# The last stage of a two-layer block, computed in pairs of tiles between the steps of the recurrence

### What is the reference?

```python
# layer 1, attention: delta rule in chunks of 32 tokens, 4 heads of 64
for i in range(1, chunk):                      # T = (I - A)^-1, row by row
    A[..., i, :i] += einsum('...j,...jc->...c', A[..., i, :i], A[..., :i, :i])
u, w = T @ v, T @ kb
def step(S, (qi, ki, ui, wi, g)):              # one chunk after the other
    u_t = ui - wi @ S
    o_i = qi @ S + (qi @ ki.T * tril) @ u_t
    return g * S + ki.T @ u_t, o_i
o = rmsnorm(o, o_norm_w)                       # per head
x = x + ga * (o @ Wo + gate * frac)            # the gate * frac part is already in x
# layer 1, last stage: int8 linear with a scale per token
h = layernorm(x) * (1 + cb) + sb
x_scale = maximum(amax(abs(h)), 1e-6) / 127
x_q = clip(round(h / x_scale), -128, 127)
x = x + gb * ((x_q @ weight_q.T) * x_scale * weight_scale + bias)
```

### Which lines change?

`delta_rule` and `layer1_back` become one function, `recurrence`. A turn of it handles two tiles (a pair) of the recurrence, the head norms and Wo product of the pair before, the layer norm and quantisation of the pair before that, and the int8 product and store of the third pair before. The last stage's instructions stand between the recurrence's on every engine, and three more turns without recurrence follow at the end. The four products share one PSUM bank, `bank`; a product waits until the one before it there has been read. `bp` shares the bank of `mtp`. Operations of the last stage work on two tiles instead of four. The blocks A are loaded back inside the front, group by group, into the memory of weights that are no longer used (`w2`); the layout is one (tile, head) on each partition. TT is cleared in two halves on two engines, and the last stage's weights are loaded and prepared before the recurrence starts.

```diff
@@ layer1_front, queue of stores @@
                 for c in range(CT):
-                    sp.dma_start(a_dram[bass.ds(g, 1), c, :, :, :, :].rearrange("o j h i x -> (o i) (j h) x"),
+                    sp.dma_start(a_dram[g, :, c, :, :].rearrange("n i x -> i n x"),
                                  AB[C * c:C * c + C, :, :, :].rearrange("p j h x -> p (j h) x")).then_inc(xout[2], 16)
...
-            with sp.Fori(0, G - 1) as g:
-                sp.wait_ge(bod, BO(g, "cos2"))
-                sp.sem_inc(sheld, 1)
-                load(g + 1)
+            def gather(g):
+                n = J * HB
+                sp.wait_ge(xout[2], (16 * g + 32) * CT)
+                for c in range(CT):
+                    sp.dma_start(AF[n * g:n * g + n, c, :, :].rearrange("n i x -> n (i x)"),
+                                 a_dram[g, :, c, :, :].rearrange("n i x -> n (i x)")).then_inc(gathered, 16)
+            for g in range(G):
+                if g + 1 < G:
+                    sp.wait_ge(bod, BO(g, "cos2"))
+                    load(g + 1)
+                if g:
+                    gather(g - 1)
                 store(g)
-            store(G - 1)
+            gather(G - 1)
+            sp.wait_ge(gathered, 16 * CT * G)
...
@@ recurrence (before: delta_rule and layer1_back) @@
-        bp = ps("bp", [P, 512]); op = ps("op", [P, 2, 512]); rp = ps("rp", [P, 512])
-        qep = atp[:, 0, 2 * P:]
+        op = ps("op", [P, 2, 512]); rp = ps("rp", [P, 512]); bank = ps("bank", [P, 512])
+        bp, qep = mtp, atp[:, 0, 2 * P:]
+        turned = bank[:].rearrange("p (h n) -> p h n", h=EH)
+        rows = bank[:].rearrange("p (j c) -> p j c", j=U)
+        turned_b = bank[:].bitcast(BF16)[:, 0:EH * U * P].rearrange("p (h n) -> p h n", h=EH)
...
-            for c in range(CT):
-                sp.dma_start(rows_of(AF[c::CT, :, :, :]), a_dram[:, c, :, :, :, :].rearrange("g j h i x -> g j (h i x)"))\
-                    .then_inc(al, 16)
...
+            def send(n):
+                sp.wait_ge(v3, V3(n, "out"))
+                sp.sem_inc(sheld, 1)
+                sp.dma_start(out_v[:, bass.ds(n * U, U), :], y[:]).then_inc(out_sent, 16)
+
+            for i in range(3):
+                load_pair(i)
+            with sp.Fori(3, NU - 1) as i:
+                load_pair(i)
+                send(i - 3)
+            for n in range(NU - 4, NU):
+                send(n)
+            sp.wait_ge(out_sent, 16 * NU + 16)
...
@@ gpsimd @@
+            def turn(i, more, two, three):
+                if more:
+                    gi_of(2 * i + 2, 0)
+                if three:
+                    residual_and_bias(i - 3)
+                if more:
+                    gi_of(2 * i + 3, 1)
+                if two:
+                    modulate(i - 2)
...
@@ scalar @@
+            def turn(i, first, second, one, two):
+                if one:
+                    squares(i - 1)
+                if first:
+                    front_uw(2 * i + 1, 1)
+                if two:
+                    spread(i - 2)
+                if one:
+                    head_spread(i - 1)
+                if first:
+                    tail(2 * i, 0)
+                    front_b(2 * i + 1, 1)
+                if second:
+                    front_uw(2 * i + 2, 0)
+                if one:
+                    take_turned(i - 1)
+                if first:
+                    tail(2 * i + 1, 1)
+                if second:
+                    front_b(2 * i + 2, 0)
...
@@ vector @@
+            def turn(i, first, second, one, two, three):
+                if first:
+                    t_s(2 * i, 0, 0)
+                if two:
+                    residual(i - 2)
+                    statistics(i - 2)
+                if first:
+                    t_s(2 * i, 0, 1)
+                    f_at(2 * i + 1, 1)
+                if three:
+                    take_turned(i - 3)
+                if one:
+                    head_sums(i - 1)
+                if first:
+                    t_s(2 * i, 0, 2)
+                    f_mt(2 * i + 1, 1)
+                if two:
+                    spread_inverse(i - 2)
+                if one:
+                    head_spread_inverse(i - 1)
+                if first:
+                    t_s(2 * i, 0, 3)
+                    f_qe(2 * i + 1, 1)
+                if two:
+                    normalise(i - 2)
+                if first:
+                    t_s(2 * i + 1, 1, 0)
+                if one:
+                    head_norms(i - 1)
+                if three:
+                    output(i - 3)
+                if first:
+                    t_s(2 * i + 1, 1, 1)
+                if second:
+                    f_at(2 * i + 2, 0)
+                if first:
+                    t_s(2 * i + 1, 1, 2)
+                if second:
+                    f_mt(2 * i + 2, 0)
+                if two:
+                    largest(i - 2)
+                if second:
+                    t_s(2 * i + 1, 1, 3)
+                    f_qe(2 * i + 2, 0)
+                if two:
+                    quantise(i - 2)
...
@@ tensor @@
+            def turn_heads(n):
+                pe.wait_ge(v1, V1(n, "on"))
+                pe.wait_ge(v3, V3(n - 2, "y"))
+                for h in range(EH):
+                    for j in range(U):
+                        last = nc.tensor.transpose(turned[:, h, j * P:(j + 1) * P], on[:, j, h * P:(h + 1) * P],
+                                                   k["ident"][:])
+                last.then_inc(m1, 1)
...
+            def turn_quantised(n, residual_first):
+                pe.wait_ge(v2, V2(n, "q"))
+                if residual_first:
+                    pe.wait_ge(v1, V1(n + 1, "x3"))
...
+            def turn(i, first, second, one, two, three):
+                if first:
+                    t_rec(2 * i, 0, 0)
+                    f_uw(2 * i + 1, 1, i)
+                    f_at(2 * i + 1, 1)
+                if three:
+                    turn_quantised(i - 3, two)
+                if first:
+                    t_rec(2 * i, 0, 1)
+                    f_mt(2 * i + 1, 1)
+                if three:
+                    linear(i - 3)
+                if first:
+                    t_rec(2 * i, 0, 2)
+                    f_qe(2 * i + 1, 1)
+                    t_ob(2 * i, 0)
+                    t_rec(2 * i, 0, 3)
+                    t_out(2 * i, 0)
+                    f_b(2 * i + 1, 1)
+                    t_rec(2 * i + 1, 1, 0)
+                if second:
+                    f_uw(2 * i + 2, 0, i + 1)
+                    f_at(2 * i + 2, 0)
+                if first:
+                    t_rec(2 * i + 1, 1, 1)
+                if second:
+                    f_mt(2 * i + 2, 0)
+                if one:
+                    turn_heads(i - 1)
+                if first:
+                    t_rec(2 * i + 1, 1, 2)
+                if second:
+                    f_qe(2 * i + 2, 0)
+                if first:
+                    t_ob(2 * i + 1, 1)
+                if one:
+                    project(i - 1, 0)
+                if first:
+                    t_rec(2 * i + 1, 1, 3)
+                    t_out(2 * i + 1, 1)
+                if second:
+                    f_b(2 * i + 2, 0)
+                if one:
+                    project(i - 1, 1)
...
+            turn(0, True, True, False, False, False)
+            turn(1, True, True, True, False, False)
+            turn(2, True, True, True, True, False)
+            with pe.Fori(3, NU - 1) as i:
+                turn(i, True, True, True, True, True)
+            turn(NU - 1, True, False, True, True, True)
+            turn(NU, False, False, True, True, True)
+            turn(NU + 1, False, False, False, True, True)
+            turn(NU + 2, False, False, False, False, True)
...
@@ build @@
-    am = nc.dram_tensor("a_blocks", [G, CT, J, HB, C, C], F32, kind="Internal").ap()
-    tt = nc.dram_tensor("t_blocks", [T, CT * HB, C * C], F32, kind="Internal").ap()
+    am = nc.dram_tensor("a_blocks", [G, J * HB, CT, C, C], F32, kind="Internal").ap()
+    tt = nc.dram_tensor("t_blocks", [T, HB, CT, C * C], F32, kind="Internal").ap()
...
+        w2 = sb("l0out_w2", [P, EH, NEXP, E], F32)
+        AF = w2[:].rearrange("p h e (i x) -> p (h e i) x", x=C).rearrange("p (c i) x -> p c i x", c=CT)
...
-        delta_rule(nc, k, d, sem, gam, o_all, kn, vk, qk, am, tt)
-        layer1_back(nc, k, d, sem, x_res, o_all, out)
+        recurrence(nc, k, d, sem, x_res, gam, AF, o_all, kn, vk, qk, tt, out)
```

More of the change, by code:

```diff
@@ L1704, in _, with recurrence @@
             turn(G + 1, 1, False, False, True)
-def delta_rule(nc, k, d, sem, gam, o_all, kn_dram, vk_dram, qk_dram, a_dram, tt_dram):
+MAGIC = 1.5 * 2.0 ** 23
+def recurrence(nc, k, d, sem, x_res, gam, AF, o_all, kn_dram, vk_dram, qk_dram, tt_dram, out):
     DF = Steps("atm", "MT", "QE", back=2)
@@ L1716, in delta_rule @@
     MT_ = Steps("rec_0", "rec_1", "rec_2", "ob", "rec_3", "o", back=2)
```

(200 more changed lines are left out.)

343 lines of the change are left out of this document (41 added, 302 removed).

### What did one profiled run look like?

The page is one execution under the profiler, slowest core; times in us unless marked ns, Lnnn a source line. Parts: engine busy times, 40 slices in busy tenths (PEclk is TensorE's granted clock), DMA queues, the critical chain, the costliest instruction groups (busy, mean ns, idle before and its releaser), DMA issues. The chain is left out here.

```text
span 3264.1 us, 91275 instructions
## 1 busy us (share of the span) xinstructions
PE 2706.5 (83%) x35152; PEld 1681.8 (52%) x35152; DVE 2269.6 (70%) x4258; ACT 1569.7 (48%) x2125; POOL 372.3 (11%) x317
## 2 busy tenths in 40 slices
PE   4887999999989998999999759999977773099944
PEld 3331366656555764667566325555545553067733
DVE  1547888878879887888899514655568885833367
ACT  0330466767667776667777651111146663033310
POOL 0227000000000000000000200000012222011134
PEclk8995799999989999999999889999988886599966
DMA  3226011011110011110110010000002223044301
GB/s 102 77 81 107 3 26 26 13 16 25 25 26 17 13 25 25 26 25 5 24 25 6 5 40 22 26 26 13 0 4 75 74 75 112 23 110 115 100 20 39
DMA packets 129637, 130.22 MB, mean 40 GB/s; under 512 B 75810, under 2 KB 107172, under 8 KB 123940
## 3 DMA queue, kind: packets, MB, share of 16 engines
q1 hardware_dynamic: 123556, 120.92, 15.6%
q10 hardware_dynamic: 4224, 4.19, 0.4%
q0 software_dynamic: 1536, 0.40, 0.1%
HBM read 78.41 MB, written 46.66 MB: 38 GB/s over the span
## 5 line engine op out<-in xcount | busy, mean ns | idle before, releaser
L646 DVE TENSOR_REDUCE attn_pm<-attn_MS 128x1 f32<-128x512 f32 (+3 forms) x2304 | 1335.9, 640 | 236.4 <-PE attn_MS L690 209.3
L630 ACT ACTIVATE attn_PT<-attn_ES 128x1024 f32<-128x1024 f32 (+5 forms) x1152 | 1039.2, 951 | 411.7 <-PE attn_ES L725 409.0
L690 PE MATMUL attn_MS<-attn_KX,attn_QX 96*32 96x512 bf16 (+10 forms) x9216 | 1053.5, 376 | 8.2 <-DVE attn_pm L646 5.6
L725 PE MATMUL attn_ES<-attn_QX,attn_KX 99*32 99x512 bf16 (+6 forms) x9216 | 784.2, 363 | 74.9 <-issue 34.1
L740 PE MATMUL attn_OP<-attn_PT,attn_VH 128*17 128x512 f32 (+2 forms) x4608 | 661.7, 567 | 13.7 <-issue 13.5
L690 PEld LDWEIGHTS attn_MS<-attn_KX,attn_QX 96*32 96x32 bf16 x9216 | 411.9, 97 | 293.6 <-issue 117.5
L725 PEld LDWEIGHTS attn_ES<-attn_QX,attn_KX 99*32 99x32 bf16 x9216 | 379.1, 97 | 221.8 <-issue 64.9
L740 PEld LDWEIGHTS attn_OP<-attn_PT,attn_VH 128*17 128x17 f32 x4608 | 192.2, 99 | 67.8 <-issue 19.6
L1100 PE MATMUL l0out_ring<-l0out_w,l0out_sT 128*128 128x512 f32 x512 | 225.0, 592 | 0.0
L685 PE MATMUL attn_MS<-attn_maskb,identb 128*32 128x128 bf16 (+3 forms) x2048 | 172.3, 207 | 42.4 <-DMA attn_QX<-qk_parts 25.9
L578 POOL TENSOR_SCALAR attn_parts<-attn_nmT 32x128 bf16<-32x128 f32 x16 | 22.6, 1413 | 1436.9 <-DVE attn_nmT L655 1436.9
(11 more groups left out here) (271 smaller groups left out, 2990.0 us busy)
## 6 DMA issues: line engine op xcount, KB each, us to landing
attn_KX<-qk_parts SPq DMA_DIRECT2D x96, 128.0 KB, 6.4
attn_QX<-qk_parts SPq DMA_DIRECT2D x96, 128.0 KB, 7.0
vk_beta<-front_vk SPq DMA_DIRECT2D x8, 1024.0 KB, 3.9
kq_transposed<-front_qkG SPq DMA_DIRECT2D x8, 1024.0 KB, 4.3
delta_VK<-vk_beta SPq DMA_DIRECT2D x32, 256.0 KB, 2.7
delta_QK<-kq_transposed SPq DMA_DIRECT2D x32, 256.0 KB, 2.8
attn_out<-attn_OS SPq DMA_DIRECT2D x128, 34.0 KB
x_res<-in_L_attn_x_dram ACTq DMA_DIRECT2D x8, 512.0 KB, 9.6
```

What stands on the lines that cost most here:

```text
L630: nc.scalar.activation(PT[u % NPT][:, 512 - wa:512 + wb], ES[half][:, 512 - wa:512 + wb], ACT.Exp, scale=DH ** -0.5).then_inc(exp_done, 1)
L646: nc.vector.tensor_reduce(pm[r][:, i, c:c + 1], MS[slot][:, 0:w], AX.X, ALU.max).then_inc(max_taken, 1)
L690: last = nc.tensor.matmul(MS[slot][r, 0:seen], QX[b][0:ROWS, i * P + 32 * g:i * P + 32 * g + 32], KX[b][0:ROWS, 512 * c:512 * c + seen], s ...
L725: last = nc.tensor.matmul(ES[half][r, o + past:o + w], KX[b][0:MAXR, kt * P + 32 * g:kt * P + 32 * g + 32], QX[b][0:MAXR, a + past:a + w], ...
```

### How fast was the old version?

| | |
|---|---|
| time, median of 3 | 3263.74 us |
| the profiled execution | 3265.86 us |
| its span in the trace | 3264.1 us |
| mean granted TensorE clock | 0.902 of full speed |
| PE, DVE, ACT, POOL busy, share of the span | 83%, 70%, 48%, 11% |

### What did the forecast say?

TensorE was taken to bound the recurrence, with VectorE's order adding stalls. 3264 - 164 (last stage) + 91 (61 longer turns, 30 last turns) - 9 (load of A) = 3182 us; predicted 3183, range 3160 to 3218.

### Did it help?

The edit saved 2.9% of the run time.

The changed kernel took 3170.97 us, the median of four runs (3166.68 to 3173.08), against 3262.56 us for the kernel before: a ratio of 0.9713, with a 95% interval of 0.9693 to 0.9732. That is 12 us under the predicted 3183 us and inside the range. The profiled execution took 3166.68 us, its span is 3164.9 us, and the mean granted TensorE clock 0.911.

The account below looks back on a forecast made before the run.

Parts of the forecast that it names:

- TensorE sets the turn: In the recurrence: TensorE, 48.98 of 50 us busy, has no room, so all added TensorE work lengthens the turn.
- the turn before: Recurrence of the kernel before: 239 us for 16 pairs, taken as 15.0 us each.
- the added TensorE work: Last stage's TensorE work put into the turns: about 50 us at full clock, 3.1 us per pair.
- the stall that VectorE's order causes: In each woven turn: large in-order VectorE pieces delay state sums and the int8 product's input, 0.7 us a turn.
- The last turns: Behind the recurrence: three turns of two tiles are left over, 10 us each, 30 us together.
- The load of A: Before the inversion: only the last group's transfer stays behind the front, giving back 9 of 20 us.
- my sum of it (82): Whole kernel: 164 us go, 91 come and 9 come back, from 3264 to 3182 us.
- The rival: In woven turns: lock step, TensorE clock towards 0.69, turns of 26 us, kernel 3300 us; slower given 0.02.

### Why was the prediction right?

**The main cause.** The last stage was a chain across engines, and it ran alone for 164.3 us. None of the engines was full in it: VectorE, the busiest, worked for 118 us of the 164 (43.60 of 50 us in the densest window), TensorE for 74. Between the recurrence's steps it costs TensorE's share of it and a pause of 0.4 us a turn: the recurrence grew from 239.3 to 298.1 us, and 27.8 us are left behind it. That is 77.7 us of the 92. The other 14.3 us come from the stretch between the last A and the inversion. With the last stage put back behind the recurrence and the pairs, the shared bank and the early load kept, the kernel took 3281.99 us, 1.0036 of the kernel before, and the gain was gone.

**TensorE sets the turn: right.** I argued that TensorE has no room in the recurrence (48.98 of 50 us busy) and that all added work lengthens the turn. With the product with Wo computed twice, the turn grew by 1.72 us, the time of the added matmuls, and the kernel took 0.9799 of the kernel before in place of 0.9713. With two more VectorE reductions in each turn, which VectorE did while it would have waited for TensorE, the turn stayed at 18.51 us and the ratio at 0.9709.

**Its size: three small misses that nearly cancel.** I put a turn at 15.0 + 3.1 + 0.7 = 18.8 us: the turn before, the added TensorE work, and the stall that VectorE's order causes. It is 18.51. The trace of the changed kernel has the added pieces, each from its start to the next product's:

```profile
2991.07 0.40 PE L2332 MATMUL delta_bank<-identb,delta_qb 128*128 128x128 bf16 x4
2991.40 0.45 PE L2291 MATMUL delta_rp<-delta_SB,delta_MTb 64*64 64x64 f32 x8
...
2991.78 1.08 PE L2261 MATMUL delta_mtp<-delta_KBD,delta_UW 128*64 128x256 f32 x8
...
2992.73 0.41 DVE L2144 TENSOR_SCALAR delta_qT<-delta_bank 128x512 bf16<-128x512 bf16 x1
...
2993.20 0.61 PE L2340 MATMUL delta_bank<-delta_wq,delta_qT 128*128 128x256 bf16 x4 [0.34 <-DVE delta_qT L2144]
2993.74 0.45 PE L2291 MATMUL delta_rp<-delta_SB,delta_MTb 64*64 64x64 f32 x8
```

The turning of the quantised pair takes 0.33 us (2991.07 to 2991.40) and the int8 product 0.54; the turning of the heads 0.58 and the two halves of the product with Wo 1.01 and 1.06: 3.52 us, where scaling the busy time at a clock of 0.67 had given 3.1. The stall that I foresaw at the int8 product's input is there, as the idle 0.34 us in front of it, but not for the reason that I gave. I had the two largest pieces, the quantising and the output, stand ahead of that input; in the trace that input, `qT`, comes from VectorE behind the layer norm's statistics, a state sum and the recurrence's causal mask. With the start-up it is 0.4 us, where I had 0.7. For a state sum TensorE waited once in 210 us, for 0.4 us. The rest is that the turn before was not full either. In the timeline of the kernel before, the same state step in three tiles, and the pause between the first two:

```profile
2949.86 0.45 PE L2020 MATMUL delta_rp<-delta_SB,delta_MTb 64*64 64x64 f32 x8
...
2955.88 1.13 PE L1973 MATMUL delta_uwp<-delta_VK,delta_TTb 128*128 128x128 f32 x8 [0.40 <-ACT delta_BB L1852]
...
2957.58 0.45 PE L2020 MATMUL delta_rp<-delta_SB,delta_MTb 64*64 64x64 f32 x8
...
2964.86 0.45 PE L2020 MATMUL delta_rp<-delta_SB,delta_MTb 64*64 64x64 f32 x8
```

The first tile took 7.72 us, with a pause of 0.40 us in it, and the next 7.28 us without one; twice 7.28 is 14.56. In the changed kernel the pause is gone: at 2979.39 and 2989.34 us that product starts 0.38 us behind the state step before it. 14.56 + 3.52 + 0.4 is 18.5. So all three terms were off by 0.3 to 0.4 us, the turn before and the stall too long and the added work too short, and that the sum came within 0.3 us is in part luck.

**The last turns: right as a sum.** I put three turns of 10 us behind the recurrence; together they are 27.8 us. The first of them takes 11.3 us (from one addition to `x_res` at 3138.21 us to the next at 3149.52), and the later ones hold fewer pieces.

**The load of A: the term that missed.** I expected 9 us back of the 20 between the load's issue and the first step of the inversion, all of it because the load runs under the front. The stretch from the last A to that step shrank by 14.3 us, and mostly for another reason; these 5.3 us are half of the 10 by which the gain (92 us) passed my sum of it (82). With A loaded back in one piece behind the front, as before the change, but in the new layout, the stretch was still 10 us shorter than before, and the kernel's ratio was 0.9704 (0.9687 to 0.9720), not to be told from the changed kernel's 0.9713. The 2 MB now go to 128 partitions with 4 KB each, where they went to 32 partitions with 16 KB in each transfer, and the small load queued behind them was there after 8.8 us in place of 17.4, counted from the first issue of A. The prediction gave the new layout no term at all. The running under the front, which it had priced at 9 us, is worth 4.3.

**The rival did not come.** It had the shared bank and VectorE's order lock step with the state chain, TensorE pause, and the clock fall towards 0.69, for a kernel of 3300 us. The granted clock is 1.00 in every window from 2850 to 3100 us of the changed kernel, with TensorE busy for 48.3 to 49.3 of each 50 us. The last stage's TensorE work, 74 us of busy time at a clock of 0.64 to 0.69 before, takes 16 times 3.52, or 56 us, in the turns. The clock falls where the recurrence ends: 0.56 in the last 28 us, where TensorE is busy for 10.3. With the last stage run by itself behind the recurrence it was 0.60, with TensorE busy for 26.49 of 50 us. The Trainium skill, "TensorE: Matmul & The Clock Gate", section "HAM oscillation — how this bites in real kernels", describes how a TensorE that works in short bursts between waits is throttled; by that, the same work inside a busy stretch keeps the full clock, and the windows of the changed kernel agree.

### What carries over to other kernels?

A stage in which no engine is full, placed behind a stage in which one engine is full, was worth weaving into it here, and its price could be read beforehand to within a few microseconds: its work on the full engine, at that stage's clock, and the turns that drain at the end. The smaller tiles that weaving needed were no saving: behind the recurrence, pairs with one shared bank took 193 us where groups of four with four PSUM tensors took 164. How much of the 29 us is the size of the tiles and how much the shared bank was not tried. When a diff changes how a transfer lies, price the transfer anew, with what is queued behind it.

### What did the runs show of the hardware?

**A load of 2 MB in two layouts.** The view of the DMA queues over the load, 40 equal slices of the window, first for the kernel before (window of 20 us), then for the kernel with A loaded late in the new layout (15 us). The digits are the mean busy share of the core's 16 DMA engines in tenths:

```profile
DMA  0000821642666634564346949596989999997655
GB/s 0 0 0 0 197 66 66 262 164 98 229 197 185 209 100 197 229 262 197 131 197 262 356 119 356 148 340 122 259 138 172 165 182 180 313 317 152 152 160 184
```

```profile
DMA  0000087767999999999999999999999999898999
GB/s 0 0 0 0 0 175 229 142 164 273 382 404 426 415 371 415 382 404 415 426 404 309 319 362 298 292 262 235 240 257 352 402 340 287 206 290 180 341 355 393
```

The rates count all that the DMA engines moved; A is the first 2 MB of it. It flows at about 200 GB/s with 32 partitions (each fourth one) and 16 KB rows, and at about 400 with 128 partitions and 4 KB rows. In the first layout the DMA engines are busy for about half of the time while A flows, in the second for nearly all of it from the eleventh slice on. Whether the count of partitions, the length of the rows or their order in device memory does it was not tried.

**VectorE and GpSimd.** The VectorE operation that makes `xs`, on two elements a partition, takes 0.16 us in the woven turns and 0.49 us in the last ones. The timeline of the changed kernel, first in a woven turn, then in one of the last:

```profile
2987.15 0.16 DVE L2130 TENSOR_SCALAR delta_xs<-delta_am 128x2 f32<-128x2 f32 x1
```

```profile
3145.66 1.26 POOL L1898 TENSOR_TENSOR delta_x3b<-x_res,delta_bi 128x512 f32<-128x512 f32 x1
...
3145.73 0.69 DVE L2126 TENSOR_REDUCE delta_am<-delta_h 128x2 f32<-128x512 f32 x1 [1.15 <-POOL delta_h L1893]
3146.45 0.49 DVE L2130 TENSOR_SCALAR delta_xs<-delta_am 128x2 f32<-128x2 f32 x1
```

GpSimd's addition ends at 3146.92 and VectorE's operation at 3146.94 us: it ends together with GpSimd's. The reduction just ahead of it, also beside the addition, took 0.69 us, against 0.68 in the woven turns. By the Trainium skill, "SBUF — State Buffer", section "SBUF: two separate sides", the two engines share a pair of ports that GpSimd, or a VectorE operation of certain kinds, holds for a whole instruction while the other waits; the rows agree, with the operation on `xs` held and the reduction not. It costs 0.3 us a turn, and only in the turns without recurrence.

**The same code, up to 15 us apart.** The attention, ahead of everything that changed and the same instructions in all six kernels, took from its last projection to its last exponential 1684.1 us before, 1672.5 in the changed kernel, and 1681.0, 1684.1, 1687.7 and 1687.4 in the four experiments, at a granted clock of 0.96 to 0.97 in each. In the changed kernel's trace the attention is 11.6 us shorter than before and the front of the second layer 4.1 us longer, which together make up the 7 us by which the profiled spans differ beyond 92. So a term of some microseconds is to be read from its own stretch and not from the span. What makes it vary stays open.
